# Local rows in chunks of 4, 4 and 2 tiles instead of 2, 4 and 4

### Which function is being tuned?

```python
x = x + attn_a(ln(x))   # causal over all 2048 positions, linear position bias, output projection Wo
x = x + ffn(ln(x))
x = x + attn_b(ln(x))   # band of +-64 positions inside the sequence, biases bq, bk, bv
x = x + ffn(ln(x))

def ffn(x):             # x_prev: the row before, zero ahead of the first
    xr = mu_r * x + (1 - mu_r) * x_prev
    xk = mu_k * x + (1 - mu_k) * x_prev
    return sigmoid(xr @ W_r.T) * (square(relu(xk @ W_k.T)) @ W_v.T)
```

### Which lines change?

The list of local chunks has its two-tile chunk last instead of first. Everything that walks the list follows: `mix_a`, `proj_b` and `mix_b`, their semaphore counts, and the first piece of the band attention that waits for the last chunk. The sum of tiles, the number of chunks and the number of DMA transfers per chunk stay. The normalising of chunk 0 in `mix_b` is placed two steps later in VectorE's order.

```diff
-LOCAL_CHUNKS = [Chunk(0, QW, 2), Chunk(2 * QW, QW, 4), Chunk(6 * QW, QW, 4)]
+LOCAL_CHUNKS = [Chunk(0, QW, 4), Chunk(4 * QW, QW, 4), Chunk(8 * QW, QW, 2)]
@@ mix_attend_band_and_mix, VectorE @@
-                if first_sums in turn_at.get(at - 1, []):
+                if first_sums in turn_at.get(at - 3, []):
                     last.normal(dve, 0)
```

### Where does the old version spend its time?

One profiled execution on the slowest core, in us unless ns is written; L12 is line 12 of the kernel. 1 busy time (PEld: TensorE's weight loads), 2 busy tenths in 40 slices (PEclk: granted clock), 3 DMA queues, 4 the chain that ended last, 5 costly groups with the idle time before them and its releaser, 6 DMA issues. The chain is left out here.

```text
span 591.0 us, 21640 instructions; the slowest of 8 cores (580.5 to 591.0 us)
## 1 busy us (share of the span) xinstructions
PE 499.5 (85%) x9242; PEld 311.7 (53%) x9242; DVE 407.6 (69%) x1606; ACT 290.3 (49%) x519; POOL 159.0 (27%) x238
## 2 busy tenths in 40 slices
PE   2799867899998999999999997879896288878596
PEld 1466613344455465564555553656664187757474
DVE  3773597889996999999668851274365578852751
ACT  1343302545575677686887676122353044545332
POOL 1443410122020241222412776333354000000243
PEclk9899957989998999999999999598999589998799
DMA  8359984775447000000000000000047540000001
GB/s 220 115 126 150 129 83 134 139 178 130 104 121 210 3 5 3 5 3 3 5 3 4 5 6 3 1 1 1 6 110 220 143 131 17 7 8 3 1 18 72
DMA packets 36290, 38.79 MB, mean 66 GB/s; under 512 B 11854, under 2 KB 30782, under 8 KB 36066
## 3 DMA queue, kind: packets, MB, share of 16 engines
q1 hardware_dynamic: 34892, 37.20, 27.8%
q0 software_dynamic: 1152, 0.17, 0.2%
q10 hardware_dynamic: 150, 0.03, 0.0%
HBM read 23.05 MB, written 7.34 MB: 51 GB/s over the span
## 5 line engine op out<-in xcount | busy, mean ns | idle before, releaser
L990 ACT ACTIVATE full_probs<-full_pS 128x464 f32<-128x464 f32 (+6 forms) x304 | 177.8, 629 | 109.6 <-PE full_pS L91 107.7
L1009 DVE TENSOR_REDUCE full_maxes<-full_pM 116x1 f32<-116x444 f32 (+7 forms) x261 | 143.6, 589 | 15.3 <-PE full_pM L91 13.8
L91 PE MATMUL full_pM<-full_k_local,full_q_local 117*32 117x401 bf16 (+19 forms) x1408 | 116.5, 333 | 3.0 <-DVE full_maxes L1018 1.1
L91 PE MATMUL full_pS<-full_q_local,full_k_local 120*32 120x232 bf16 (+5 forms) x1920 | 101.4, 282 | 4.9 <-issue 2.4
L940 PE MATMUL full_pO<-full_probs,v_far 128*17 128x232 f32 (+6 forms) x1216 | 99.1, 399 | 0.2
L1018 DVE CUSTOM_DVE_ANT_0 masked<-full_pM,mask_wide 116x380 bf16<-116x380 f32 (+9 forms) x160 | 83.0, 527 | 14.1 <-issue 12.8
L91 PEld LDWEIGHTS full_pS<-full_q_local,full_k_local 120*32 120x32 bf16 (+1 forms) x1920 | 46.1, 96 | 41.5 <-ACT full_probs L990 22.1
L1398 ACT ACTIVATE band_probs<-band_pS 128x1024 f32<-128x1024 f32 (+2 forms) x40 | 37.3, 942 | 59.6 <-PE band_pS L104 56.8
L91 PEld LDWEIGHTS full_pM<-full_k_local,full_q_local 117*32 117x32 bf16 (+1 forms) x1408 | 37.2, 94 | 47.1 <-DVE full_maxes L1009 21.5
L1409 DVE CUSTOM_DVE_ANT_0 band_masked<-band_pM,mask_q 128x160 bf16<-128x160 f32 (+1 forms) x138 | 36.4, 314 | 16.6 <-issue 15.8
L940 PEld LDWEIGHTS full_pO<-full_probs,v_far 128*17 128x17 f32 (+2 forms) x1216 | 32.0, 98 | 9.7 <-issue 2.0
(11 more groups left out here) (204 smaller groups left out, 864.7 us busy)
## 6 DMA issues: line engine op xcount, KB each, us to landing
full_k_local<-k_parts SPq DMA_DIRECT2D x12, 200.5 KB
full_k_local<-k_parts SPq DMA_DIRECT2D x6, 401.0 KB
proj_a_xt<-in_L_attn_a_x SPq DMA_DIRECT2D x4, 512.0 KB, 10.1
full_q_local<-q_parts SPq DMA_DIRECT2D x24, 72.5 KB
full_q_local<-q_parts SPq DMA_DIRECT2D x12, 145.0 KB
band_q_op<-q_parts SPq DMA_DIRECT2D x12, 145.0 KB, 2.9
band_k_op<-k_parts SPq DMA_DIRECT2D x12, 145.0 KB, 2.8
band_q_op<-proj_b_parts SPq DMA_DIRECT2D x12, 116.0 KB, 2.9
```

Source lines behind the costliest of these rows:

```text
L91: mm = pe.matmul(out[first:end], stationary[:, first:end], moving, start=start, stop=stop)
L990: act.activation(probs[0:rows, u % 2, 2 * pair:2 * pair + 2, unit.lo:unit.width], pS[0:rows, pair, :, unit.lo:unit.width], ACT.Exp).then_i ...
L1009: dve.reduce_max(out, bank[0:QW, 0:p.width], AX.X).then_inc(ring_read, 1)
```

### How fast was the old version?

| | |
|---|---|
| median of 3 runs | 593.47 us (590.55 to 631.12) |
| profiled execution, its own time | 592.78 us |
| its span, slowest core (core 0) | 591.0 us |
| spans of the 8 cores | 580.5 to 591.0 us |
| granted TensorE clock, per core | 0.928 to 0.947 of full |
| busy share: PE, DVE, ACT, POOL | 85%, 69%, 49%, 27% |

### What was predicted before the run?

The prediction took TensorE as the limit in both feed-forward stages once it has work, with idle and low-clock time to gain. It summed -3 + 0.5 - 1 + 0.8 = -2.7 us to 590.5 us, range 586.5 to 595.0.

### What happened to the run time?

New time over old: 1.0064, so slower.

| | before | after |
|---|---|---|
| median time | 592.94 us (20 runs) | 594.33 us (20 runs) |
| ratio of the undisturbed runs | | 1.0064, 95% interval 1.0037 to 1.009 |
| profiled execution, spans of the 8 cores | 580.5 to 591.0 us | 582.7 to 591.4 us (core 7 the slowest) |
| mean of the 8 spans | 584.9 us | 587.8 us |

A forecast was written before the change was run, and what follows sets the result against it.

The forecast's parts named there:

- Second projection: In `proj_b`: start costs +0.5 us, DMA issues per chunk stay, 2 us of the 4.1 us operand wait covered, -1 counted.
- Nearly all of the band attention is untouched: Band attention after `proj_b`: the change was said to leave the full attention and nearly all of this stage untouched.
- First feed-forward: In `mix_a`: TensorE's clock rises about 4 us sooner, four tiles of products cover chunk 1's preparation; -3 us.
- Second feed-forward: In `mix_b`: chunk 0's first product starts about 1.8 us later, a 0.8 us gap is filled; +0.8 us altogether.
- The strongest way to the other side: In `mix_a`: clock doesn't rise earlier or falls during the difference wait, leaving the last stage's later start; about 595.5 us.

### Why the forecast of a small gain was wrong

The forecast was 590.5 us, 2.7 us faster. The measured ratio is 1.0064 (1.0037 to 1.009), about 3.8 us slower. The median of 594.33 us lies in the range of 586.5 to 595.0 and within 2%, but on the other side. Stage times here are means over the 8 cores of a profile.

**The main cause is the order of chunks in the second projection.** Its operands for the band attention leave through SyncE's queue, which takes 0.5 to 0.65 us for most issues, 14 a chunk, whatever the chunk's size. With a two-tile chunk first, the second chunk's operands were ready before the queue had finished the first's issues: it ran without a gap, 26.4 us for 40 issues from the first to the last operand of the near heads (the half of the heads that the band attention starts on). With a four-tile chunk first, the second chunk's first operand follows 10.8 us after the first's on every core, the queue needs 8.7 to 8.9, and it stands idle for 2 us; some issues are slower too, which adds 1.4 us, and it takes 29.8 us. It also starts 2.0 us later after `proj_b` (7.9 in place of 5.9 us), as all of the first operand's steps are twice as wide.

With this part made alone, the time from `mix_a` to the end was 223.0 us against 221.1 before, and the mean span of the cores over ten executions was 1.7 us longer (0.2 to 3.3). With this part put back alone, the queue took 26.4 us again and the time from `mix_a` to the end was 220.5 us, against 224.4 and 222.9 in two profiles of the full change: the other two parts, a gain in the first feed-forward and a loss in the second, nearly cancel. With the chunks of the full change and only the value products moved, each chunk's behind the next chunk's query and key products, so that the queue had no gap, it was 220.9; the same move in the kernel before gave 220.3, so the move itself isn't the gain.

That the order costs time is thus shown by stages and by mean spans; that the idle queue is how it costs rests on the stages. The repair of the queue does not show in whole times: the kernel with the value products moved had a ratio of 1.0025 and a mean span 1.9 us (0.1 to 3.6) over the kernel before, no less than the full change's 1.7 when timed again. The ratios with the part put back (1.0022), made alone (1.0039) and of the move in the kernel before (1.0001) have intervals of 0.3 to 0.4% either side and do not separate.

Step by step:

- **Second projection: a later start costs 0.5 us, "the DMA issues per chunk stay", and the longer lead of score pieces covers 2 us of the wait for the last chunk's operands, 1 us counted: this step failed.** The number of issues stayed, but not when the queue could make them, and that was put at nothing. The cover came in full: behind the wait the 8 pieces and what follows them took 4.5 us, where 12 pieces had taken 6.5. But the queue started 2.0 us later, not 0.5, and needed 3.4 us more, so the last issue came 5.4 us later against `proj_b`'s start; its data were used 1.25 us sooner after it. That is 5.4 less 1.25 less 2.0, or 2.2 us: from `proj_b`'s first transpose to the first negated maxima, which the band attention takes from all 20 pieces, it took 43.8 us, not 41.6, where start and cover together were put at a gain of 0.5. The wait itself was 5.8 us on the slowest core (4.1 before).
- **"Nearly all of the band attention is untouched": failed as well.** The first exponential of the second group of heads (group 1) came 8.3 us after its negated maxima in every core before, and 9.8 us in the mean after. The store of the maxima stands on SyncE's queue behind the 24 loads of the far heads. These now start 21.5 us ahead of group 1's negated maxima, not 23.5 (means), and on three cores they were not done when the store could go. Below, that queue after, core 0: the store follows the last load at once, 6.3 us after the negated maxima, where it is 3.7 to 3.8 us on cores that aren't held up.

```profile
486.79 0.60 SPq L1241 DMA_DIRECT2D band_k_op<-k_parts  x1
487.43 3.16 SPq L1225 DMA_DIRECT2D band_q_op<-band_max_parts  x3
```

  Before, the same core had 3.4 us between the two:

```profile
486.33 0.55 SPq L1241 DMA_DIRECT2D band_k_op<-k_parts  x1
490.25 2.43 SPq L1225 DMA_DIRECT2D band_q_op<-band_max_parts  x3
```

  TensorE's wait for it, 482 to 495 us after, was 3.8 us (1.6 us before, 487 to 497):

```profile
PE band_pS L91 <- DMA band_q_op<-band_max_parts: 3.8, 1, 3.8
```

  These rows show that the queue makes the long cases. They don't make all of it: on the five cores that were not held up, the store was issued 3.7 us after the negated maxima as before, but the stretch was 8.7 to 9.6 us. That excess comes after the issue, between the store and the first scores; its cause wasn't isolated, and it isn't steady: with the second feed-forward put back, the two cores that were not held up had 8.3 us. With the store issued by ScalarE at 3.8 to 3.9 us, the stretch was 9.2 us in the mean (8.9 to 9.6), so another issuer didn't shorten it; as no core of that run would have been held up, it doesn't tell whether the long cases would go. The Trainium skill, "DMA: Bandwidth & Descriptors", section "Issuing engines are not separate DMA queues", says that starting DMAs from several engines saves only the time to initiate them, as they share the 16 DMA engines. This run agrees, with 8.9 to 9.6 us from ScalarE against 8.7 to 9.6 from SyncE where nothing stood ahead.
- **First feed-forward, TensorE's clock rises earlier and more products cover the next chunk's preparation, -3 us: right in kind, too large.** `mix_a` went from 54.7 to 52.2 us in the first pair of profiles. The clock did rise earlier: on the slowest core the first four-tile projection took 5.48 us, the second 3.71, and on core 0 the granted clock up to the first product was 0.84, and 0.64 before. But over all profiles the gain is 1.4 us (53.75 in four with a two-tile chunk first, 52.4 in seven with a four-tile one). The forecast read 6.42 us for chunk 1's projection on core 0 and called it twice its time at full clock, where it is 1.7 times (3.71); and in those four profiles 17 of 32 cores had 3.71 us already. With a four-tile chunk first, all 56 have it. Made alone, this part gave a ratio of 0.9964 (0.9921 to 1.0007).
- **Second feed-forward, a later first product, +0.8 us: right.** Its first product came 1.8 us later after its first transpose (5.67 in place of 3.90), and the stage took 39.2 us in place of 38.1: +1.0 us, and 1.0 to 1.2 in three pairs of kernels that differ in it.
- **The strongest way to the other side**, a clock in the first feed-forward that doesn't rise earlier, was not the way it went: that stage got shorter. The queue was not among the ways considered.

By stages of the first pair of profiles: -2.5 (`mix_a`), +2.2 (to the first maxima), +2.6 (band attention, 1.5 of it group 1's store), +1.0 (`mix_b`): +3.3 us, near the measured 3.8. Of the band attention's loss, 1.1 us lie outside the store stretch. They go with TensorE's clock: in that stage it was granted the lower level for 11.0 us in the mean, 8.0 before. Over the 8 cores of all eleven profiles, the 13 with a store stretch over 10 us had 12.4 us at the lower level and 82.4 us of band attention, the 48 with 8.3 to 8.5 us had 8.6 and 79.6 us. Whether the longer wait lets the clock fall was not tested, and the loss is not steady: the second profile of the full change has the longer stretch (9.7 us) and a band attention of 79.7 us, as before. The second measurement of the full change gave a smaller ratio, 1.0023 (0.9994 to 1.0052), with a sum of stages 1.8 us over before.

### What carries over to other kernels?

When work is cut in chunks of unequal size, look for the serial queue that each chunk feeds, and when it runs dry: if its cost per chunk doesn't fall with the chunk's size, a small first chunk gives it work early and lets the operands get ahead of it. Here 8.9 us of issues against 10.8 us between operands left it idle behind a four-tile start, while a two-tile start kept it full. One list of chunks for three stages ties together parts that want different orders; the feed-forward that starts cold on TensorE gained from a large first chunk, and the one whose first chunk waits for normalising and differencing lost. Where an untouched stage moves by more than the effect from run to run, compare stages over all cores, then the mean span of the cores over many executions, and say what the whole times do not show. And a time read on one core, as the 6.42 us were, is worth looking up on the others before it is priced.

### What did the runs show of the hardware?

- A DMA issue mostly held SyncE's queue for 0.5 to 0.65 us, for 232 and for 464 columns alike. One or two issues of each chunk after the first took longer, mostly 0.9 to 1.9 us and at most 2.3, so that six issues could take 4.9 us and not 3.8. The Trainium skill, "DMA: Bandwidth & Descriptors", section "Issuing engines are not separate DMA queues", calls the time to initiate a DMA usually small against the DMA itself. One issue is so here, against the 2.9 us from issue to landing; but 40 of them in a row took 26.4 us and set the pace.
- The same four-tile projection on TensorE took 5.9 to 6.5 us on six cores and 3.71 us on the other two of one execution of the kernel before, after the same work. The Trainium skill, "TensorE: Matmul & The Clock Gate", Part 1, names two levels of its clock, 1.2 and 2.4 GHz, and the trace agrees: the granted clock is full or half in every stretch. The projection's 16 products at full clock take 3.62 to 3.71 us; the eight at the start of `mix_a` take 3.76 us on core 0, and eight late in the stage of the kernel after 1.89 us. So the 6.42 us of core 0 is an engine at the lower level for most of the time.
- Over the 8 cores of all eleven profiles, `mix_a` is 0.41 us longer for each microsecond that TensorE spent at the lower level in it (6 to 17 us, correlation 0.98).
- The full attention, which no kernel changes, ended between 363.2 and 368.8 us (mean of the 8 cores) in the eleven profiled executions.
